# Four of eight row tiles of the second layer norm's input go to TensorE as float16 pairs turned by DMA

**Profile.** How to read it: one execution, slowest core, us unless ns; L and a number is a source line. 1 busy time by engine, 2 the same in 40 slices (tenths; PEclk the granted TensorE clock), 3 DMA queues, 4 the chain that set the end, 5 groups by cost and what they waited for, 6 DMA issues and landing times.

```text
span 80.1 us, 1461 instructions
## 1 busy us (share of the span) xinstructions
PE 75.0 (94%) x445; PEld 50.5 (63%) x445; DVE 58.2 (73%) x200; ACT 49.7 (62%) x85; POOL 39.1 (49%) x70
## 2 busy tenths in 40 slices
PE   4999999999999999999999999999999999997920
PEld 1333555454466789999975566676677787995700
DVE  4488896878199995999898768536826744969870
ACT  4994767999769869999097078869607121911000
POOL 6972299958995989999998400521000000000000
PEclk9999999999999999999999999999999999999999
DMA  0799999999999999999314784600600600024595
GB/s 0 201 350 409 417 419 415 407 411 409 414 401 409 407 411 411 405 411 197 79 63 199 159 332 172 122 9 0 122 9 0 262 12 0 0 98 164 211 376 200
DMA packets 9704, 19.01 MB, mean 237 GB/s; under 512 B 4960, under 2 KB 4960, under 8 KB 9696
## 3 DMA queue, kind: packets, MB, share of 16 engines
q1 hardware_dynamic: 9552, 18.91, 65.4%
q10 hardware_dynamic: 144, 0.00, 0.1%
HBM read 13.67 MB, written 4.19 MB: 223 GB/s over the span
## 4 chain that ended last, share of the span: by engine, by line
PE 89%; DVE 6%; issue 1%; DVEq 0%
PE bank L711 35%; PE bank L775 19%; PE bank L801 13%; PE bank L762 9%; DVE x_all L577 4%; PE bank L794 4%; PE bank L796 3%; PE bank L795 3%; PE bank L697 2%; PE bank L781 1%; DVE warm L580 0%; DVE top_at L560 0%; DVE one_hot L563 0%; PE bank L753 0%; DVE top L559 0%
## 5 line engine op out<-in xcount | busy, mean ns | idle before, releaser
L711 PE MATMUL bank<-q,a1T 128*128 128x512 f16 x128 | 32.6, 379 | 0.0
L240 POOL TENSOR_SCALAR q<-ctx_f,fixed,given 128x1024 uint8<-128x1024 f32 x16 | 19.0, 1197 | 4.4 <-DMA ctx_f<-in_ctx_dram 4.1
L543 DVE SCALAR_TENSOR_TENSOR x_all<-bank,fixed,x_all 128x512 f32<-128x512 f32 x16 | 11.8, 746 | 9.2 <-PE bank L711 9.2
L711 PEld LDWEIGHTS bank<-q,a1T 128*128 128x128 f16 x128 | 11.9, 98 | 10.0 <-issue 1.6
L775 PEld LDWEIGHTS bank<-wT,x2T 128*128 128x128 f32 x128 | 16.6, 190 | 2.0 <-ACT x2T L377 0.5
L775 PE MATMUL bank<-wT,x2T 128*128 128x136 f32 x128 | 17.5, 280 | 0.0
L377 ACT COPY x2T<-bank 128x512 f32<-128x512 f32 x16 | 9.2, 578 | 6.4 <-PE bank L762 6.3
L577 DVE SCALAR_TENSOR_TENSOR x_all<-bank,offset,x_all 128x512 f32<-128x512 f32 x16 | 11.5, 748 | 1.7 <-PE bank L796 1.7
L801 PE MATMUL bank<-warm 128*128 128x512 f16 x35 | 10.7, 471 | 1.2 <-DVE warm L580 1.2
L383 ACT ACTIVATE unread<-x_all,ln 128x1024 bf16<-128x1024 f32 x8 | 9.2, 1148 | 3.2 <-DVE ln L548 3.2
L498 DVE BATCH_NORM_STATS2 stats<-x_all 128x6 f32<-128x512 f32 x16 | 10.5, 683 | 0.4 <-DMA x_all<-in_x_dram 0.3
(11 more groups left out here) (86 smaller groups left out, 87.5 us busy)
## 6 DMA issues: line engine op xcount, KB each, us to landing
ctx_f<-in_ctx_dram SPq DMA_DIRECT2D x16, 512.0 KB, 14.1
x_all<-in_x_dram SPq DMA_DIRECT2D x7, 512.0 KB, 14.2
out_dram<-x_all SPq DMA_DIRECT2D x6, 512.0 KB, 2.6
out_dram<-x_all SPq DMA_DIRECT2D x4, 256.0 KB, 2.1
wT<-in_down_dram SPq DMA_DIRECT2D x1, 544.0 KB, 13.4
x_all<-in_x_dram SPq DMA_DIRECT2D x2, 256.0 KB, 3.7
bT<-in_up_dram SPq DMA_DIRECT2D x1, 512.0 KB, 17.8
a1T<-a SPq DMA_TRANSPOSE x4, 3.1
```

Source lines behind the costliest of these rows:

```text
L240: ts(low_bytes(q2[:, k, :]), ctx_f[:, n, :], r_s2, g_z2, ALU.mult, ALU.add).then_inc(q2_ready, 1)
L543: stt(out=x_half(t, h), in0=banks[MAIN[t][h]][:, :], scalar=s12, in1=x_half(t, h), op0=ALU.mult, op1=ALU.add, accum_out=col(SUM0 + h, t)). ...
L711: return nc.tensor.matmul(banks[MAIN[t][h]][:, :], a1T[:, t, k, :], q2[:, k, H * h:H * h + H], start=(k == 0), stop=(k == K - 1))
```

**Starting point.**

| what | before |
|---|---|
| time, median of 3 runs (lowest to highest) | 81.81 us (81.79 to 82.93) |
| the profiled execution's own time | 81.9 us |
| span of the profile | 80.1 us |
| TensorE busy | 75.0 us (94%) |
| VectorE busy | 58.2 us (73%) |
| ScalarE busy | 49.7 us (62%) |
| GpSimd busy | 39.1 us (49%) |
| granted TensorE clock | 1.00 |
| share of TensorE in the chain of waits | 89% |

**Task.**

```python
def fake_quant(x, s, z):
    q = jnp.clip(jnp.round(x / s + z), 0.0, 255.0)
    return (q - z) * s

# cross attention stand-in
x = x + jnp.matmul(fake_quant(layernorm(x), s1, z1), fake_quant(ctx, s2, z2))

# routed low-rank layer: 8 experts of rank 16, the best one is taken
y = layernorm(x)
logits = jnp.einsum('bsd,ed->bse', y, route_w)
topk_v, topk_idx = jax.lax.top_k(logits, 1)
route_weight = jax.nn.one_hot(topk_idx[..., 0], 8) * topk_v
h = jnp.einsum('bsd,erd->bser', y, A)
x = x + jnp.einsum('bser,eor->bso', route_weight[..., None] * h, Bw)
```

**Change tried.** Tiles 3 to 6 no longer go through `transpose_x2`, `copy_x2T` and the float32 `logits`. Instead x2 is scaled to a fixed root mean square and split into a float16 high part (ScalarE) and a float16 low part (GpSimd, in two steps), both are turned by DMA, and TensorE multiplies high x high, high x low and low x high with a float16 split of the weights, in 24 matmuls of 136 columns. The weights are squared, scaled and split once. The second ctx is quantised block by block as the last tile of the first batch lets go of q2, products of tiles 4 and 5 run block by block, the loads stand in another order, and so do the lists of all engines. There are five fewer warm-up matmuls at the start (22 in place of 27). The main product, `lora`, `pick` and the stores keep their work.

```diff
-    WARM = 27
+
+    SPLIT = (3, 4, 5, 6)
+    WHOLE = tuple(t for t in range(T) if t not in SPLIT)
+    LOW_ON_POOL = (3, 4, 5, 6)
+
+    REST = 2
+
+    TOP = 2.0 ** 15
+    WARM = 22
     PRE = 5
...
+        def x2_split(t):
+            return ctx_f[:, SPLIT.index(t), :].bitcast(F16)
+
+        def x2_split_T(t):
+            return ctx_f[:, len(SPLIT) + SPLIT.index(t), :].bitcast(F16).rearrange("p (k m) -> p k m", m=P)
...
-        MAIN = [(0, 1), (2, 3), (4, 5), (6, 7)] + [(0, 1)] * 4
-        TURN = [(0, 1), (0, 1)] + [(4, 5)] * 6
+        MAIN = [(0, 1), (2, 3), (4, 5), (6, 7), (4, 5), (0, 1), (4, 5), (0, 1)]
+        TURN = {0: (0, 1), 1: (0, 1), 2: (4, 5), 7: (0, 1)}
         LOGIT = [2, 3, 6, 7, 6, 7, 6, 7]
-        LORA = [(0, 1)] + [(2, 3)] * 6 + [(0, 1)]
+        LORA = [(0, 1)] + [(2, 3)] * 6 + [(4, 5)]
...
+            def transpose_high(t):
+                sp.wait_ge(high_ready, SPLIT.index(t) + 1)
+                sp.dma_start_transpose(x2_split_T(t)[:, 0:K, :], x2_split(t)[:, 0:D]).then_inc(high_landed[t], 16)
+
+            def transpose_low(t):
+                sp.wait_ge(low_ready[t], 1)
+                sp.dma_start_transpose(x2_split_T(t)[:, K:2 * K, :], x2_split(t)[:, D:2 * D]).then_inc(low_landed[t], 16)
...
             load_x(1)
-            load_x(2)
             load_ctx(0, 0)
             load_ctx(0, 1)
+            load_x(2)
             load_ctx(0, 2)
             load_ctx(0, 3)
+            load_x(3)
             load_ctx(0, 4)
             load_ctx(0, 5)
-            load_x(3)
             load_ctx(0, 6)
             load_ctx(0, 7)
             load_w()
+            load_b()
             load_x(4)
+            load_x(5)
+            load_x(6)
             load_ctx(1, 0)
-            load_x(5)
-            load_b()
             load_ctx(1, 1)
-            load_x(6)
             load_ctx(1, 2)
+            load_x(7)
             load_ctx(1, 3)
             load_ctx(1, 4)
+            transpose_a1(4)
             load_ctx(1, 5)
-            load_x(7)
+            transpose_a1(5)
             load_ctx(1, 6)
             load_ctx(1, 7)
-
-            transpose_a1(4)
             store(0)
-            transpose_a1(5)
+            transpose_a1(6)
+            transpose_high(3)
+            transpose_a1(7)
+            transpose_low(3)
             store(1)
+            transpose_high(4)
+            transpose_low(4)
+            transpose_high(5)
+            transpose_low(5)
             store(2)
-            transpose_a1(6)
-            transpose_a1(7)
+            transpose_high(6)
+            transpose_low(6)
             store(3)
...
-                    pool.wait_ge(main_done, 2 * HEAD)
+                    if k == 0:
+                        pool.wait_ge(main_done, 2 * HEAD - 2)
+                    if k < K - 1:
+                        pool.wait_ge(block_free, max(1, k - REST + 1))
+                    else:
+                        pool.wait_ge(main_done, 2 * HEAD)
...
+            def scale_x2(t):
+
+                pool.wait_ge(scale2_ready, SPLIT.index(t) + 1)
+                if t == LOW_ON_POOL[0]:
+                    pool.wait_ge(b_lo_ready, 1)
+                else:
+                    pool.wait_ge(low_ready[LOW_ON_POOL[LOW_ON_POOL.index(t) - 1]], 1)
+                link(ts(bT[:, :], x_all[:, t, :], ln2[:, SCALE2, t:t + 1], None, ALU.mult))
+
+            def low_part_of_x2(t):
+                pool.wait_ge(high_ready, SPLIT.index(t) + 1)
+                tt(x2_split(t)[:, D:2 * D], bT[:, :], x2_split(t)[:, 0:D], ALU.subtract).then_inc(low_ready[t], 1)
...
+            low_part_of_b()
             centre_w()
             newton(4)
-            low_part_of_b()
             quantise_ctx(1, 0)
+            newton(5)
             quantise_ctx(1, 1)
+            take_offset(3)
             quantise_ctx(1, 2)
-            newton(5)
+            take_offset(4)
             quantise_ctx(1, 3)
             quantise_ctx(1, 4)
+            newton(6)
             quantise_ctx(1, 5)
             quantise_ctx(1, 6)
             quantise_ctx(1, 7)
-            newton(6)
-            take_offset(4)
             take_offset(5)
             newton(7)
+            scale_x2(3)
+            low_part_of_x2(3)
             take_offset(6)
+            scale_x2(4)
             take_offset(7)
+            low_part_of_x2(4)
+            scale_x2(5)
+            low_part_of_x2(5)
+            scale_x2(6)
+            low_part_of_x2(6)
...
+            def square_w():
+
+                act.wait_ge(w_landed, 16)
+                nc.scalar.activation(unread3[:, :].rearrange("p (k e) -> p k e", e=E), wT[:, :, 0:E], ACT.Square,
+                                     accum_out=w_rows[:, W:W + 1])
+                nc.scalar.activation(unread2[:, :].rearrange("p (k e) -> p k e", e=ER), wT[:, :, E:W], ACT.Square,
+                                     accum_out=w_rows[:, W + 1:W + 2]).then_inc(w_squared, 1)
+
+            def high_part_of_w():
+                act.wait_ge(w_ready, 1)
+                act.wait_ge(w_scaled, 1)
+                nc.scalar.activation(w_split[:, 0, :, 0:E], wT[:, :, 0:E], ACT.Identity, scale=w_scale[:, 0:1])
+                nc.scalar.activation(w_split[:, 0, :, E:W], wT[:, :, E:W], ACT.Identity, scale=w_scale[:, 1:2]).then_inc(w_high_ready, 1)
+
+            def root2(t):
+                act.wait_ge(ms2_ready, SPLIT.index(t) + 1)
+                nc.scalar.activation(ln2[:, ROOT2, t:t + 1], ln2[:, MS2, t:t + 1], ACT.Sqrt, scale=N / TOP ** 2).then_inc(root2_ready, 1)
+
+            def high_part_of_x2(t):
+                act.wait_ge(scale2_ready, SPLIT.index(t) + 1)
+                if t == SPLIT[0]:
+
+                    act.wait_ge(q2_ready, K)
+                nc.scalar.activation(x2_split(t)[:, 0:D], x_all[:, t, :], ACT.Identity,
+                                     scale=ln2[:, SCALE2, t:t + 1]).then_inc(high_ready, 1)
...
+            def mean_square2(t):
+                dve.wait_ge(sq_ready, t + 1)
+                link(ts(col(VAR2, t), col(SQSUM, t), 1.0 / N, EPS, ALU.mult, ALU.add))
+                ts(col(MS2, t), col(NMEAN2, t), col(NMEAN2, t), col(VAR2, t), ALU.mult, ALU.add).then_inc(ms2_ready, 1)
+
+            def scale2(t):
+
+                mark(nc.vector.reciprocal(col(INV2, t), col(VAR2, t)))
+                dve.wait_ge(root2_ready, SPLIT.index(t) + 1)
+                nc.vector.reciprocal(col(SCALE2, t), col(ROOT2, t)).then_inc(scale2_ready, 1)
+
+            def gain2(t):
+                seen()
+                mark(ts(col(GAIN2, t), col(ROOT2, t), col(ROOT2, t), col(INV2, t), ALU.mult, ALU.mult))
+
+            def scales_of_w():
+                dve.wait_ge(w_root_ready, 1)
+                link(ts(w_size[:, :], w_root[:, :], 1e-18, None, ALU.max))
+                mark(ts(unscale[:, :], w_size[:, 0:1], w_size[:, 1:2], None, ALU.mult))
+                nc.vector.reciprocal(w_scale[:, :], w_size[:, :]).then_inc(w_scaled, 1)
+
+            def low_part_of_w():
+                dve.wait_ge(w_high_ready, 1)
+                stt(out=w_split[:, 1, :, 0:E], in0=wT[:, :, 0:E], scalar=w_scale[:, 0:1], in1=w_split[:, 0, :, 0:E],
+                    op0=ALU.mult, op1=ALU.subtract)
+                stt(out=w_split[:, 1, :, E:W], in0=wT[:, :, E:W], scalar=w_scale[:, 1:2], in1=w_split[:, 0, :, E:W],
+                    op0=ALU.mult, op1=ALU.subtract).then_inc(w_low_ready, 1)
...
-                pe.wait_ge(q2_ready, k + 1)
-                if k == 0:
-                    pe.wait_ge(a1T_low, t + 1)
-                    if t == HEAD - 1:
-
+                first = 0 if t < HEAD else K
+                pe.wait_ge(q2_ready, first + k + 1)
+                if t < HEAD:
+                    if k == 0:
+                        pe.wait_ge(a1T_low, t + 1)
+                        if t == HEAD - 1:
+
+                            pe.wait_ge(a1T_high, t + 1)
+                    if k == K // 2:
                         pe.wait_ge(a1T_high, t + 1)
-                if k == K // 2:
-                    pe.wait_ge(a1T_high, t + 1)
-                if k == K - 1:
+                elif k == 0:
+                    pe.wait_ge(a1T_landed[t], 16)
+                    if t == HEAD:
+
+                        pe.wait_ge(joined, 6)
+                        pe.wait_ge(x2T_ready, 2 * len([u for u in WHOLE if u < 3]))
+                    else:
+                        pe.wait_ge(res_ready, 2)
+                if t == HEAD - 1 and k == REST:
+
+                    pe.wait_ge(rest_ready, 1)
+                    pe.wait_ge(q2_ready, K)
+                    add_rest(t, (0, 1))
+                elif t != HEAD - 1 and k == K - 1:
                     pe.wait_ge(rest_ready, 1)
                     add_rest(t, (0, 1))
                 for h in range(2):
                     last = product(t, h, k)
                     if k == K - 1:
                         last.then_inc(main_done, 1)
+                if t == HEAD - 1 and REST <= k < K - 1:
+                    last.then_inc(block_free, 1)
...
```

(290 more changed lines are left out.)

103 lines of the change are left out of this document (45 added, 58 removed).

**After the run.** Run time went up by 4.2%.

The changed kernel took 85.84 us in the median of 4 runs (85.51 to 88.15), beside 82.03 us for the kernel before on the same chips: a ratio of 1.042, 95% interval 1.037 to 1.048. It is slower by 4%. Runs that the comparison sets aside as disturbed are left out of every ratio here, but not out of the medians and spreads.

A forecast was written before the change was run, and what follows sets the result against it. TensorE, busy for 94% of the span, was taken to bound the kernel where the change acts. 81.8 - 5.4 saved + 1.3 given back = 77.7 us, between 75.8 and 80.3.

The forecast's parts named there:

- The saving on TensorE: Four split tiles: 24 float16 matmuls at 1.4 us replace 2.74 us of float32 work, saving 1.35 us a tile, 5.4 us.
- the smaller group of warm-up matmuls: Kernel start: five fewer fills might start the product up to a microsecond earlier; counted as nothing, since products await quantised context.
- 3.6 us a tile on GpSimd: Per split tile on GpSimd: a scaling like the 1.2 us quantisation plus a subtraction like the 2.36 us row, in series.
- The other 4.65 us: the start: GpSimd's chain for tiles 4 to 6: tile 4's scale was forecast to come near 49.5 us.
- this queue: Second-context loads behind two transposes of a1 in one queue: may hold TensorE half a microsecond more.
- The strongest way to the other side: Low parts of tiles 5 and 6 land some 4 us later, TensorE stands still, ending near 81.5 us; no separate chance.
- The tail: After the last logits to the end: stays as it was, about 8.4 us.
- such a wait: TensorE waiting for turned split tiles: tiles 4 to 6 land about a microsecond late, within 1.3 us given back in all.

**Why the prediction was wrong: GpSimd's chain was sized from the wrong row, and its start from nothing.**

The change was forecast to bring 81.8 us to 77.7 us; it took 85.8 us. The main cause of the measured outcome is GpSimd's work on the low part of the four split tiles, above all a scaling that takes 2.84 us in the form in which it was written. With a second operation added to that one instruction, a multiplication by 1.0, it takes 1.11 us, and the kernel takes 83.1 us, a ratio of 1.009 to the kernel before (0.986 to 1.032) where the change alone has 1.042 (1.037 to 1.048). In ratios the forecast was 0.950: 3.3 of the 9.2 points between it and the result went with that one operation, 2.2 more when three late loads were left out as well (0.987), and 3.7 stay open.

- **The saving on TensorE was right.** 24 float16 matmuls were estimated at 1.4 us a tile in place of 2.74 us. With the scaling mended the chain shows them at 0.95 us for sixteen and 0.47 us for eight, 1.42 us together, so 1.32 us a tile and 5.3 us for four, where 5.4 were forecast. It did not fall out of the span, because TensorE no longer bounded it: its idle time grew from 5.1 to 13.3 us. The fall of its busy time, 4.1 us (5.9 us with the late loads left out and the scaling mended), does not measure the saving, since 2.2 us of it are the smaller group of warm-up matmuls (10.7 to 8.5 us). Nothing shows that these saved time: between 5 and 25 us TensorE was idle for 2.2 us where it had been busy throughout. The forecast had counted nothing for them.

- **The step that failed: 3.6 us a tile on GpSimd.** The scaling was priced like the quantisation, 1.2 us for as many numbers, because it has the same operation name and size. But the quantisation has two operations in one instruction and the scaling had one, and it took 2.84 us. The subtraction, priced at 2.36 us, took 2.14 us. A tile costs 5.0 us, 5.2 with the gaps. The prediction had GpSimd end tile 6 at 60.3 us; it ended at 70.0 us, 9.7 us late. Three tiles from the start of tile 4's scaling took 70.0 - 54.15 = 15.85 us and not 3 x 3.6 = 10.8 us: that is 5.05 us of the 9.7.

- **The other 4.65 us: the start.** Tile 4's scaling was put at 49.5 us, with no working given, and began at 54.15 us. GpSimd was at work on tile 3 until 53.84 us, and tile 4's scale itself came only at 53.6 us. Both go back to the last block of ctx: GpSimd could begin tile 3 only at 48.76 us, after quantising it, and the product from which tile 4's scale is made needs it too. Its load landed at 45.7 us; SyncE had issued it at 37.6 us, after waiting for two quantised a1 tiles in front of it, where before the change the last load had been issued by 24.3 us. The prediction gave this queue half a microsecond. With the scaling mended alone tile 4's began at 53.59 us, still waiting for its scale; with the three late loads left out as well it began at 49.85 us, near the forecast, and GpSimd ended tile 6 at 61.6 us, 1.3 us after the forecast's 60.3.

- **What that queue cost TensorE.** It stopped for 2.7 us, and after the stop ten matmuls took 3.75 us where four take 0.86 us in the chain of the run with the mended scaling, so 1.6 us more, at a granted clock of 0.66. With the scaling mended, leaving the three loads out (three other blocks are quantised again in their place) brought 83.1 us down to 81.05 us. The intervals of the two ratios overlap a little (0.981 to 0.994 for the second), and the loads' traffic is left out too, so not all of it need be the wait.

- **Moving the loads does not cure it.** With the three loads ahead of the two turnings of a1 the kernel took 86.6 us: TensorE stopped for 3.7 us for the turned a1 in place of 2.7 us for the ctx. In the changed kernel TensorE reaches the second batch at 36.8 us, where it was 42.2 us in the chain before, and its data are not there. What the change frees in front of that point is spent waiting.

- **The strongest way to the other side was the right one, at less than half its size.** The prediction named low parts that land 4 us late and a time of 81.5 us. Tile 6's landed at 73.1 us, not at 63.4.

- **The tail was right.** From the end of the last logits to the end of the span it is 84.2 - 76.5 = 7.7 us, forecast as 8.4.

What stays open is the rest. Without the late loads and with the mended scaling the span is 78.7 us, some 2.7 us above the 76.0 us that the prediction's 77.7 us of time stand for (the time lies 1.7 us above the span in the profile before). In that run the chain passes through turnings by DMA, one of them 4.6 us and behind a store in the same queue, but TensorE stood still for the turned high parts for 1.5 us in all, 0.3 us of it for that one, and the forecast had already given back about a microsecond for such a wait. So the turnings are not shown to be the 2.7 us. No run took that store away, and none put the warm-up matmuls or the first loads back, though TensorE's 2.2 us of idle time before 25 us stay in that run as well. Moving the low parts to VectorE alone gave 84.9 us: it frees GpSimd but fills VectorE's list, and the two effects were not separated.

**What to carry to other kernels.**

Work that is moved off the bounding engine has to be priced by a row of the same instruction form on the engine that receives it, and its whole chain laid out to its landing, with its start taken from the queue in front of it; four tiles at 1.6 us more each went with 3.3 of the 4.2% that this change lost. When the bounding engine gets faster, ask first where it will next meet data that come at a fixed time, because what is saved in front of that point is only waited out. Before a load is put behind a transfer that waits for a computation, count what the loads behind it feed.

**What the runs showed of the hardware that was not expected.**

One operation on GpSimd was slower than two: multiplying 128x1024 float32 numbers by a column took 2844 ns, and the same multiplication with a second one by 1.0 took 1115 ns. The Trainium skill ("GPSIMD Engine Reference", section "Engine selection") says that an operation with one input runs roughly at line rate there. The 1115 ns may be called that, beside the 1.28 us of a VectorE instruction and the 1.15 us of a ScalarE instruction on as many numbers in the kernel after; the 2844 ns of the one-operation form are 2.6 times as long, and here the measurement decides.

GpSimd and VectorE held each other up. In the run with the three loads left out and the mended scaling, VectorE's low part of the weights, which reads two tensors of SBUF, met a quantisation on GpSimd. The timelines of VectorE and of GpSimd:

```profile
42.11 2.14 DVE L689 SCALAR_TENSOR_TENSOR w_split<-wT,w_scale,w_split 128x1024 f16<-128x1024 f32 x1
```

```profile
39.52 3.66 POOL L292 TENSOR_SCALAR q<-ctx_f,fixed,given 128x1024 uint8<-128x1024 f32 x3
43.16 1.30 POOL L309 TENSOR_SCALAR offset<-a_sum,fixed 128x1 f32<-128x1 f32 x1
44.43 0.19 POOL L298 TENSOR_SCALAR ln<-mean_var 128x1 f32<-128x1 f32 x1
```

The same VectorE instruction took 1.28 us in the kernel after, where GpSimd was idle beside it. Here it stayed until 44.25 us, some 1.1 us after the quantisation had ended at 43.2, and the small GpSimd instruction behind that took 1.30 us where its group's mean in the kernel after is 0.34 us. The Trainium skill ("SBUF — State Buffer", section "Who interferes with whom") says that a VectorE instruction with two inputs in SBUF contends with a GpSimd instruction that reads SBUF, and calls the ports they share an exclusive lock. The trace agrees with it: VectorE's instruction ended 1.1 us after GpSimd's, nearly its own time alone. With the second operation alone it was the other way round: VectorE's instruction kept its 1.27 us, and a quantisation that began beside it took 1.86 us in place of 1.20 us.
